# Grouped attention of the second block: one unrolled pipeline of 64 four-head units in place of a loop over four key-value groups

## The edit

The loop over groups becomes straight code. A unit is now one sequence and four heads, so there are 64 units, ordered by half group (one group, 400 tokens): four sequences with heads 0 to 3, then the same four with heads 4 to 7. Each step of PE has the scores of unit s, one query tile that lies six ahead, a quarter of one of the two output results of a half group that is done (two of its eight heads), the values of unit s-3 and the transposes of unit s-2. The tiles that a unit reads are half as long (400 elements for 800), the query tiles and the attention outputs have two buffers of one half group each, the query and output weights two buffers of one group each. The barrier after keys and values is replaced by counters, and the copy of a group's values (vg) is gone. Removed lines are left out here.

```diff
...
         st2 = ExitStack()
         kr = sb("kr", [P, G2, T], stack=st2)
         v2 = sb("v2", [S, B, G2 * P], stack=st2)
...
+        wq2 = sb("wq2", [P, 2, NC, HG * P], stack=st2)
+        wo2 = sb("wo2", [P, 2, HG, D], stack=st2)
+        wk2 = sb("wk2", [P, NC, G2 * P], stack=st2)
+        wv2 = sb("wv2", [P, NC, G2 * P], stack=st2)
+        ksw = sb("ksw", [P, 4, HALF], stack=st2)
+        tk = sb("tk", [P, 4, HALF], stack=st2)
+        q2 = sb("q2", [P, 2, HG, HALF], stack=st2)
+        qsw = sb("qsw", [P, 2, HALF], stack=st2)
+        qt = sb("qt", [P, 2, HALF], stack=st2)
+        o2 = sb("o2", [P, 2, HG, HB, S], stack=st2)
+        d2 = sb("d2", [S, 3, 4, S], stack=st2)
+        p2 = sb("p2", [S, 2, 4, S], stack=st2)
+        pt2 = sb("pt2", [S, 2, 4 * S], stack=st2)
+        mx2 = sb("mx2", [S, 2, 4], stack=st2)
+        su2 = sb("su2", [S, 3, 4], stack=st2)
+        sm2 = sb("sm2", [S, 3, 4], stack=st2)
         st2.close()
         lg2 = sb("lg2", [S, B, E1], stack=st)
         sc2 = sb("sc2", [S, B, E1], stack=st)
...
         xl = {k: [sem(f"xa_{k}{i}") for i in range(2)] for k in ("ldf", "ldq")}
         xb = {k: sem(f"xb_{k}") for k in ("tab", "ldt", "ldn", "rot", "nrot", "z", "one", "kth", "kl", "q2", "fill", "free",
                                           "nmx", "nmh", "qm", "s", "ex", "ap", "ad", "pv", "raw", "sums", "inv", "cx")}
...
+        fs = {k: sem(f"f_{k}") for k in ("ldk", "k", "kw", "kc", "ka", "v", "ve", "m",
+                                         "ldq", "ldo", "q", "qw", "qc", "qs", "qa", "o", "oa")}
         fin, done, stored = sem("fin"), sem("done"), sem("stored")
         block = ctx.enter_context(nc.Block())
...
         NA = H1 // HI
         ST_XA, ST_XB = ST_N2 + 1, ST_N2 + 2
         ST_N3 = ST_XB + 1
...
+        ST_R0 = ST_N3 + 1
+        ST_F, ST_R1 = ST_R0 + 1, ST_R0 + 2
         ST_RT1, ST_MOE1, ST_STORE = ST_R1 + 1, ST_R1 + 2, ST_R1 + 3
...
         def unit_columns(m):
             return slice(m * P, m * P + P) if m < MT - 1 else slice(HQ - P, HQ)
...
+        U2, LEAD = 2 * B * G2, 6
+        def unit2(v):
+            x, k, i = v // HG, v % HG // 4, v % 4
+            return x, k, x % 2 * HB + i
+        def query_bank(n):
+            return 4 + n if n < 4 else 4 + n % 2
         def half(h):
             return slice(h * HALF, (h + 1) * HALF)
...
             sp.dma_start(wk2[:], a["L1_ffn_Wk"].rearrange("(c p) n -> p c n", p=P)).then_inc(fs["ldk"], 16)
             sp.dma_start(wv2[:], a["L1_ffn_Wv"].rearrange("(c p) n -> p c n", p=P)).then_inc(fs["ldk"], 16)
             for n in range(2):
...
+                sp.dma_start(rope2[:, n, :], a["rope_f"][n]).then_inc(fs["ldk"], 16)
             wq2_d = a["L1_ffn_Wq"].rearrange("(c p) n -> p c n", p=P)
             wo2_d = a["L1_ffn_Wo"].rearrange("(g h p) n -> g p h n", p=P, h=HG)
             def load_wq2(t):
...
+                sp.dma_start(wq2[:, t % 2], wq2_d[:, :, t * (HG * P):(t + 1) * (HG * P)]).then_inc(fs["ldq"], 16)
             def load_wo2(t):
...
+                sp.dma_start(wo2[:, t % 2], wo2_d[t]).then_inc(fs["ldo"], 16)
+            for t in range(2):
+                load_wq2(t)
+                load_wo2(t)
+            for t in range(ST_N3, ST_F):
                 end_stage(sp, t)
...
+            for t in range(2, G2):
+                sp.wait_ge(fs["q"], (t - 1) * (2 * HG))
+                sp.wait_ge(fs["ldq"], t * 16)
+                load_wq2(t)
+                sp.wait_ge(fs["o"], (t - 1) * 4)
+                sp.wait_ge(fs["ldo"], t * 16)
+                load_wo2(t)
             end_stage(sp, ST_F)
             wg1 = a["L1_ffn_Wg"].rearrange("e (c p) n -> e p c n", p=P)
             wu1 = a["L1_ffn_Wu"].rearrange("e (c p) n -> e p c n", p=P)
...
             for t in range(ST_N3, ST_F):
                 end_stage(pool, t)
...
+            def add_queries(n):
+                pool.wait_ge(fs["qs"], n + 1)
+                q = q2[:, n // HG % 2, n % HG]
+                pool.tensor_tensor(q, q, qt[:, n % 2], ALU.add).then_inc(fs["qa"], 1)
+            def normalise2(v):
+                pool.wait_ge(at["rec"], U0 + v + 1)
+                if v >= 2:
+                    pool.wait_ge(at["t"], U0 + v - 1)
+                pool.tensor_tensor(p2[:, v % 2], d2[:, v % 3], sm2[:, v % 3, :, None].to_broadcast([S, 4, S]),
+                                   ALU.mult).then_inc(at["norm"], 1)
+            for n in range(LEAD):
+                add_queries(n)
+            for s in range(U2 + 1):
+                if s >= 1:
+                    normalise2(s - 1)
+                if s + LEAD < U2:
+                    add_queries(s + LEAD)
             end_stage(pool, ST_F)
             end_stage(pool, ST_R1)
             low_weights(moe1, ms1, 0, 0, True)
...
             H = P // 2
             for n in range(2 * G2):
                 act.wait_ge(fs["k"], n + 1)
+                if n >= 4:
+                    act.wait_ge(fs["ka"], n - 3)
                 for lo, hi in ((slice(0, H), slice(H, P)), (slice(H, P), slice(0, H))):
...
+                    act.activation(ksw[lo, n % 4], PS[hi, n, 0:HALF], ACT.Copy).then_inc(fs["kw"], 1)
             for b in range(B):
                 act.wait_ge(fs["v"], b + 1)
...
+                act.activation(v2[:, b, :], PS[0:S, b, :], ACT.Copy).then_inc(fs["ve"], 1)
+            def swap_queries(n):
+                act.wait_ge(fs["q"], n + 1)
                 if n >= 2:
...
+                    act.wait_ge(fs["qs"], n - 1)
+                bank = query_bank(n)
+                act.activation(qsw[0:H, n % 2], PS[H:P, bank, 0:HALF], ACT.Copy).then_inc(fs["qw"], 1)
+                act.activation(qsw[H:P, n % 2], PS[0:H, bank, 0:HALF], ACT.Copy).then_inc(fs["qw"], 1)
+            def exps2(v):
+                act.wait_ge(at["sub"], U0 + v + 1)
+                act.activation(d2[:, v % 3], d2[:, v % 3], ACT.Exp, scale=SCALE1).then_inc(at["exp"], 1)
+            def keep_turned2(v):
+                act.wait_ge(at["t"], U0 + v + 1)
+                if v >= 2:
+                    act.wait_ge(at["pv"], U0 + v - 1)
+                act.activation(pt2[:, v % 2], PS[0:S, 2, 0:4 * S], ACT.Copy).then_inc(at["pte"], 1)
+            def keep_values2(v):
+                x, k, b = unit2(v)
+                act.wait_ge(at["pv"], U0 + v + 1)
+                if v % HG == 0 and x >= 2:
+                    act.wait_ge(fs["o"], 2 * x - 2)
+                act.activation(o2[:, x % 2, 4 * k:4 * k + 4, b % HB, :], PS[:, 3, 0:4 * S].rearrange("p (h s) -> p h s", s=S),
+                               ACT.Copy).then_inc(at["pve"], 1)
+            for n in range(LEAD):
+                swap_queries(n)
+            for s in range(U2 + 3):
+                if s < U2:
+                    exps2(s)
+                if s + LEAD < U2:
+                    swap_queries(s + LEAD)
+                if s >= 3:
+                    keep_values2(s - 3)
+                if 2 <= s < U2 + 2:
+                    keep_turned2(s - 2)
             end_stage(act, ST_F)
             norm("r1", R)
             end_stage(act, ST_R1)
...
             end_stage(dve, ST_R0)
...
+            dve.wait_ge(fs["ldk"], 64)
             cq, sn = (rope2[:, n, None, :].to_broadcast([P, HB, S]) for n in range(2))
             for n in range(2 * G2):
...
+                k_ = kr[:, n // 2, half(n % 2)].rearrange("p (b s) -> p b s", s=S)
+                w_, t_ = (t[:, n % 4].rearrange("p (b s) -> p b s", s=S) for t in (ksw, tk))
                 dve.wait_ge(fs["kw"], 2 * n + 2)
                 dve.tensor_tensor(t_, PS[:, n, 0:HALF].rearrange("p (b s) -> p b s", s=S), cq, ALU.mult).then_inc(fs["kc"], 1)
                 dve.tensor_tensor(w_, w_, sn, ALU.mult).then_inc(fs["m"], 1)
                 dve.wait_ge(fs["kc"], n + 1)
                 dve.wait_ge(fs["m"], n + 1)
...
+                dve.tensor_tensor(k_, t_, w_, ALU.add).then_inc(fs["ka"], 1)
+            def rotate_queries(n):
+                dve.wait_ge(fs["qw"], 2 * n + 2)
+                dve.tensor_tensor(q2[:, n // HG % 2, n % HG].rearrange("p (b s) -> p b s", s=S),
+                                  PS[:, query_bank(n), 0:HALF].rearrange("p (b s) -> p b s", s=S), cq, ALU.mult).then_inc(fs["qc"], 1)
                 if n >= 2:
...
+                    dve.wait_ge(fs["qa"], n - 1)
                 dve.tensor_tensor(qt[:, n % 2].rearrange("p (b s) -> p b s", s=S), qsw[:, n % 2].rearrange("p (b s) -> p b s", s=S),
                                   sn, ALU.mult).then_inc(fs["qs"], 1)
...
+            def shift2(v):
+                bank = PS[0:S, v % 2, 0:4 * S].rearrange("p (h s) -> p h s", s=S)
+                dve.wait_ge(at["s"], U0 + v + 1)
+                dve.tensor_reduce(mx2[:, v % 2], bank, AX.X, ALU.max).then_inc(at["mx"], 1)
+                dve.wait_ge(at["mx"], U0 + v + 1)
+                if v >= 3:
+                    dve.wait_ge(at["norm"], U0 + v - 2)
```

(194 more changed lines are left out.)

## The program it belongs to

```python
def _L1_ffn_ref(hidden_states, ln1_w, ..., Wq, Wk, Wv, Wo, ...):
    H, NH, KVH, HD = 256, 32, 4, 128
    B, S, _ = hidden_states.shape            # 8, 100
    resid = hidden_states
    h = _rmsnorm(hidden_states, ln1_w)
    q = _rope((h @ Wq).reshape(B, S, NH, HD), pos)
    k = _rope((h @ Wk).reshape(B, S, KVH, HD), pos)
    v = (h @ Wv).reshape(B, S, KVH, HD)
    k, v = (jnp.repeat(t, NH // KVH, axis=2) for t in (k, v))
    scores = jnp.einsum('bqhd,bkhd->bhqk', q, k) / jnp.sqrt(jnp.float32(HD))
    scores = jnp.where(causal[None, None], scores, jnp.float32(-1000000000.0))
    attn = jax.nn.softmax(scores, axis=-1)
    o = jnp.einsum('bhqk,bkhd->bqhd', attn, v).reshape(B, S, NH * HD) @ Wo
    x = resid + o
    ...                                      # mixture of 32 experts follows
```

## The kernel as it stood

| measure | value |
|---|---|
| median of 3 runs | 1727.09 us (1719.85 to 1728.97) |
| profiled execution | 1731.41 us |
| its span | 1729.6 us |
| PE busy in the span | 1523.8 us (88%) |
| DVE busy | 915.1 us (53%) |
| ACT busy | 592.4 us (34%) |
| POOL busy | 720.3 us (42%) |
| mean granted clock of PE | 0.916 |

### Its profile

How to read it: one execution, slowest core, us unless ns; L and a number is a source line. 1 busy time by engine, 2 the same in 40 slices (tenths; PEclk the granted TensorE clock), 3 DMA queues, 4 the chain that set the end, 5 groups by cost and what they waited for, 6 DMA issues and landing times. The chain is left out here.

```text
span 1729.6 us, 19632 instructions
## 1 busy us (share of the span) xinstructions
PE 1523.8 (88%) x6852; PEld 1061.8 (61%) x6852; DVE 915.1 (53%) x1402; ACT 592.4 (34%) x945; POOL 720.3 (42%) x509
## 2 busy tenths in 40 slices
PE   6897998899978999999999977789797978599998
PEld 3675565444436666667667543465555555499997
DVE  2654112256575767766766435745647272444454
ACT  2332121123313433433443433434434332234343
POOL 1741002046646887877875630423323141133331
PEclk7887998599988999999999998989899989699999
DMA  7004112500001101101100020000000000344441
GB/s 277 1 1 143 43 43 81 187 23 22 1 35 52 53 1 52 53 1 52 53 1 18 1 75 1 25 1 24 24 24 24 24 0 2 94 114 128 117 125 47
DMA packets 60297, 88.33 MB, mean 51 GB/s; under 512 B 7557, under 2 KB 44613, under 8 KB 60231
## 3 DMA queue, kind: packets, MB, share of 16 engines
q1 hardware_dynamic: 59206, 85.82, 15.7%
q0 software_dynamic: 1024, 1.64, 0.3%
HBM read 81.92 MB, written 5.41 MB: 50 GB/s over the span
## 5 line engine op out<-in xcount | busy, mean ns | idle before, releaser
L661 POOL TENSOR_TENSOR xc<-xc,prob 121x800 f32<-121x800 f32 x112 | 230.2, 2055 | 68.9 <-ACT prob L891 60.5
L891 ACT ACTIVATE prob<-PS 121x800 f32<-121x800 f32 x192 | 159.1, 837 | 266.4 <-PE PS L1756 266.4
L1219 DVE TENSOR_REDUCE mx<-PS 128x1 f32<-128x482 f32 (+1 forms) x312 | 185.2, 642 | 73.1 <-PE PS L1736 72.4
L585 POOL TENSOR_TENSOR e_wl<-e_wf,e_wh 128x768 fp32r<-128x768 f32 x33 | 70.8, 2146 | 202.4 <-ACT e_wh L815 159.2
L683 POOL TENSOR_TENSOR q<-q,qt 128x400 f32<-128x400 f32 x64 | 66.0, 1031 | 212.5 <-DVE qt L1338 212.5
L1771 PE MATMUL PS<-prob,kvn 121*64 121x400 f32 (+1 forms) x768 | 142.4, 522 | 0.9 <-ACT prob L891 0.9
L1753 PE MATMUL PS<-qs,kth 128*121 128x400 f32 (+1 forms) x384 | 115.7, 385 | 21.2 <-DMA qm<-nml 18.3
L1735 PE MATMUL PS<-kth,qs 128*128 128x482 f32 (+1 forms) x312 | 125.8, 403 | 8.2 <-DVE kl L1212 5.8
L1736 PE MATMUL PS<-kl,qm 66*128 66x482 f32 (+1 forms) x312 | 121.4, 389 | 0.0
L547 POOL TENSOR_TENSOR p<-d,sm 100x800 f32<-100x800 f32 x48 | 73.1, 1522 | 112.6 <-DVE sm L1041 112.6
L1756 PE MATMUL PS<-qm,kl 66*121 66x400 f32 (+1 forms) x384 | 108.5, 366 | 0.0
(11 more groups left out here) (248 smaller groups left out, 3191.3 us busy)
## 6 DMA issues: line engine op xcount, KB each, us to landing
e_wb<-routing SPq DMA_DIRECT2D x32, 400.0 KB, 3.9
wgu<-in_L_ffn_gate_up_proj SPq DMA_DIRECT2D x8, 1024.0 KB, 14.6
krt<-in_ctx_T SPq DMA_DIRECT2D x8, 722.0 KB, 4.1
ksw<-in_ctx_Tswap SPq DMA_DIRECT2D x8, 722.0 KB, 5.8
wdn<-in_L_ffn_down_proj SPq DMA_DIRECT2D x8, 512.0 KB, 8.7
wq<-in_L_ffn_Wq SPq DMA_DIRECT2D x4, 1024.0 KB, 5.2
wo<-in_L_ffn_Wo SPq DMA_DIRECT2D x4, 1024.0 KB, 5.3
e_wf<-in_L_ffn_Wg SPq DMA_DIRECT2D x32, 128.0 KB, 2.1
```

The costliest lines, as they stand in the source:

```text
L661: pool.tensor_tensor(accp, accp, prob[:, n % RING], ALU.add).then_inc(xb["ap"], 1)
L891: act.activation(prob[0:k, n % RING], PS[0:k, 2 * (n % 2):2 * (n % 2) + 2, 0:GC], ACT.Exp).then_inc(xb["ex"], 1)
L1219: dve.tensor_reduce(mx3[:, m, g:g + 1], PS[:, 4 + k % 3, 0:SEG[g][1]], AX.X, ALU.max).then_inc(xb["free"], 1)
```

## A guess before measuring

The prediction took TensorE and its waits for the softmax to bound the loop. 310 us of steps plus about 10 and 13 us made 333 us against 384, about 51 us gained: 1676 us, range 1656 to 1704 us.

## Measured

Change in run time: -4.5%.

The changed kernel takes 1648.76 us (1647.25 to 1650.68, 4 runs) against 1728.03 us (1719.85 to 1731.96, 4 runs): a ratio of 0.9548, 95% interval 0.9511 to 0.9584, or 79.3 us less. That is faster than the lower end of the forecast range, 1656 us.

What follows compares the result with a forecast made beforehand.

Steps and rivals of the forecast that it cites:

- TensorE's waits for the softmax and the low clock after them bound the loop: Attention loop: a group's pass takes 96.0 us, TensorE busy 80.78 us at clock 0.95, with a 7.42 us softmax wait.
- giving up three of the four fills and drains was the removal: Attention pipeline: no matrix product goes; three of four fills and drains, the barrier and the values copy do.
- products between dependent ones helped: Attention steps: query and output products placed between dependent products, for nearly full clock; no separate size given.
- 4.85 us for each of 64 steps: Attention steps: 76.7 us of TensorE work a pass gives 4.8 us a step, taken as 4.85, 310 us in all.
- 23 us for the first query tiles and the last outputs: Pipeline ends: six query tiles and rotation about 10 us, last unit's chain and outputs about 13 us.
- 333 us from the first query to the last output in place of 384 us, a gain of 51 us: Whole attention loop: 310, 10 and 13 us together, against four passes of 96 us before.
- The loop through VectorE and ScalarE, 3.8 to 4.3 us a step: Each step's maximum, subtraction, exponential, swapped copies and rotation: the closest other limit, a little under TensorE's 4.8 us.
- smaller units pay fixed costs twice and that POOL slows VectorE's multiplications: Attention steps, strongest way to the other side: 5.8 us a step, kernel about 1737 us; chance of slower 0.03.

## Afterwards

### Why the change gained more than forecast

The main cause of the 79.3 us is that TensorE hardly waits any more in the attention. From the first key product to the next norm the kernel took 414.5 us before and 331.7 us after; TensorE's idle time there fell from 63.9 to 7.9 us, and the same products were busy 26.8 us less, at a granted clock of 0.99 instead of 0.93. About 20 us of the 26.8 are the clock (busy time at the lower level, which is half the speed, fell from 44.8 to 4.9 us); the rest goes with the fewer waits, as told below. Several parts of the change share in this. With query and output products put back in blocks, 39.3 us of the 82.9 came back (outputs alone 25.6, query tiles alone 15.7). With only the fills and drains of the pipeline back, four instead of one, 24.2 us. With both, 56.3 us. With the loop written out alone, in the kernel before, that stretch was 4.0 us shorter in one profiled execution, and the whole time showed no difference (ratio 0.9983, 0.9949 to 1.0016). Some 22.6 us remain for units of half the size, the missing barrier (about 1 us) and the other order of the products; which of these brought them stays open.

- **That TensorE's waits for the softmax and the low clock after them bound the loop: right.** The wait for the first values, 7.4 us in each of the loop's four passes, is 1.5 us and comes once. From the first query tile to the last output TensorE's granted clock is 1.00.
- **That giving up three of the four fills and drains was the removal, and that products between dependent ones helped: right in kind, with the larger part on the second.** Each undone alone, the fills and drains cost 24.2 us and the blocks 39.3 us. The waits of 7.4 us did not go with the fills: with four fills put back TensorE's longest wait in the attention was 1.5 us, and with the blocks put back as well 1.9 us. What stayed changed in that run were above all the smaller units, to which the forecast gave no gain, and the order of the products around them.
- **4.85 us for each of 64 steps: too high, and the larger of the two terms that failed.** A full step took 4.60 us, and over 64 steps the error is 64 x 0.25 = 16 us. The forecast took TensorE's work from its busy time in a pass of the loop times the mean clock. But busy time also holds the ends of products that nothing follows up: eight score products last 0.87 us in the records, and in a full step the next product starts 0.70 us after them. Before a wait that end is booked as busy, so a stretch with many waits looks busier. A step of the fill (the first steps, which have no outputs yet) takes 3.80 us where TensorE's own work is 3.26 us, and only 0.27 of the 0.54 us is booked as idle. With four fills and with query tiles and outputs in blocks, the kernel has the same products as the changed one, at a mean clock of 0.99 in both, and is busy 340.6 us against 323.8 us; about 3 us of this is one more stretch at the lower clock.
- **23 us for the first query tiles and the last outputs: counted twice.** The busy time of a pass already held all its query and output products, so the six tiles ahead and the outputs at the end were in the 64 steps. Measured, first query to last output is 303.0 us (1081.66 to 1384.62), and 64 x 4.60 = 294.4 us, so fill and drain add 8.6 us beyond the steps. That is 14 us too much.
- **333 us from the first query to the last output in place of 384 us, a gain of 51 us: the sum fails by these two terms.** 303.0 us were measured against 333, which is the 30 us that were missed; the loop before was sized well (384 us in the forecast, 384.8 us measured). The whole time was forecast 27 us too high and left the range at its lower end.
- **The loop through VectorE and ScalarE, 3.8 to 4.3 us a step, as the closest other limit: right.** Steps without outputs show it: TensorE's own work in them is 3.26 us, but they take 3.80 us, waiting for the transposed probabilities. In the fill VectorE's cosine multiplication comes every 3.80 us too (1111.00 and 1114.80 us), each time after 0.96 us of waiting for ScalarE's swapped copy. With outputs in the step TensorE needs 4.60 us and never waits. This is also why the spread pays: a step without outputs runs at the loop's pace, and the outputs left out then come on top. With the outputs in blocks the steps ahead of a block took 3.80 to 4.28 us, the block 10.91 us.
- **That smaller units pay fixed costs twice and that POOL slows VectorE's multiplications, as the way to a slower kernel: it did not come.** The subtraction took 0.574 us for 400 elements a partition against 0.991 us for 800, so two of the smaller take 0.16 us more than one of the larger, but TensorE does not wait for it in a full step. The multiplication by the sines became faster, not slower, as the next rows show.

Groups of VectorE in the attention after the change (busy us, mean ns, idle before):

```profile
L1366 DVE TENSOR_TENSOR qt<-qsw,rope 128x400 f32<-128x400 f32 x64 | 38.6, 603 | 0.0
L1377 DVE TENSOR_TENSOR d<-PS,mx 100x400 f32<-100x400 f32 x64 | 36.8, 574 | 2.2
L1362 DVE TENSOR_TENSOR q<-PS,rope 128x400 f32<-128x400 f32 x64 | 36.7, 574 | 68.2 <-ACT qsw L966 68.1
```

The sine multiplication, both of whose operands lie in SBUF (PSUM is PS in the rows), took 0.603 us on average after and 1.07 us in a pass before, at the same 400 elements. The cosine multiplication, which reads one operand from PSUM, is 0.57 us in both.

### What to carry to other kernels

Where a dependent chain is a little shorter than the products that could fill it, put a share of the independent products into every step: here 25.6 us hung on whether eight output quarters stood in eight steps or in one block. Size a pipelined stage as the number of steps times the longest engine's work in a full step, and add only idle time for fill and drain, not the work done in it. Take an engine's work from the distance between starts in an undisturbed run of products, not from busy time times the mean clock, since waits lengthen what is booked as busy.

### What the runs showed of the hardware

The slow sine multiplications were those that ran beside POOL. Timeline of the kernel before, around one of them:

```profile
1208.89 0.55 DVE L1334 TENSOR_TENSOR q<-PS,rope 128x400 f32<-128x400 f32 x1
1209.05 1.52 POOL L547 TENSOR_TENSOR p<-d,sm 100x800 f32<-100x800 f32 x1 [3.06 <-DVE sm L1041]
...
1209.36 1.64 DVE L1338 TENSOR_TENSOR qt<-qsw,rope 128x400 f32<-128x400 f32 x1
```

It takes 1.64 us while POOL's multiplication runs until 1210.57 us, and its own end, 1211.00 us, is 0.43 us after that. Of the 64 sine multiplications before, 56 overlapped an operation of POOL and took 0.76 to 1.65 us, and the other eight took 0.56 us. In the changed kernel the sine multiplication falls between POOL's two operations of a step, and from 1150 to 1300 us all 32 of them took 0.562 to 0.567 us. The Trainium skill, "SBUF — State Buffer", section "Who interferes with whom", says that a DVE instruction with two SBUF inputs contends with a GpSimd instruction that reads SBUF; the traces agree, with 0.56 us apart from POOL's work and 1.64 us beside it, and with no change for the multiplication that has one input in PSUM.

After the wait of 7.42 us in the kernel before, four value products took 3.01 us, and later in the same pass 1.51 us, which are the two levels of 1.2 and 2.4 GHz: the granted clock stood at 0.50 from 1220.49 to 1230.73 us. The lower level did not come with the long waits alone. Six of the ten stretches at 0.50 in the loop lie behind waits of 1.8 to 2.7 us. In the kernel with four fills and with query tiles and outputs in blocks one came behind a row of waits of 0.64 to 0.70 us. Windows of one stretch of each (the granted clock is the third figure from the end):

```profile
1152.22:1155.64 3.42, 3.42 (x13) 2.43 (x12) 0.00 (x0) 1.56 (x2) 0.00 (x0) 0.50 0.00 0
```

```profile
1323.12:1329.95 6.83, 6.24 (x13) 3.29 (x12) 0.00 (x0) 1.51 (x3) 0.00 (x0) 0.50 0.01 4
```

That kernel has 47.3 us of idle time in its stretch, in waits of at most 1.9 us inside the attention, and still a mean granted clock of 0.99. The Trainium skill, "TensorE: Matmul & The Clock Gate", section "Why this matters for your kernels", advises against long idle gaps between bursts of products, since they bring the clock down. The traces agree for the four waits of 7.4 us, with 0.50 behind each, and differ in that shorter waits went ahead of the lower level as well.
